# Layer norm outputs split between VectorE and ScalarE in a two-layer transformer kernel

**Profile.** The page is one execution under the profiler, slowest core; times in us unless marked ns, Lnnn a source line. Parts: engine busy times, 40 slices in busy tenths (PEclk is TensorE's granted clock), DMA queues, the critical chain, the costliest instruction groups (busy, mean ns, idle before and its releaser), DMA issues. The chain is left out here.

```text
span 453.7 us, 6884 instructions
## 1 busy us (share of the span) xinstructions
PE 402.9 (89%) x2410; PEld 251.1 (55%) x2416; DVE 337.7 (74%) x841; ACT 156.3 (34%) x235; POOL 139.1 (31%) x160
## 2 busy tenths in 40 slices
PE   7899879999999997999986999999878789867784
PEld 3476447745556555666554677775444357643343
DVE  4488328478545999859999768678895955699896
ACT  3466524423322111232263334332116343440331
POOL 4009900018700631524462642231212121011230
PEclk9999999589999998999999999999999969989899
DMA  8820000003212033222798940692000860000001
GB/s 275 251 68 1 7 4 1 2 0 117 93 48 71 0 93 92 94 92 94 166 212 130 158 148 3 99 170 34 1 0 30 134 94 3 1 1 4 20 14 58
DMA packets 33714, 32.69 MB, mean 72 GB/s; under 512 B 3876, under 2 KB 32784, under 8 KB 33680
## 3 DMA queue, kind: packets, MB, share of 16 engines
q1 hardware_dynamic: 31088, 28.99, 28.9%
q0 software_dynamic: 992, 1.68, 1.2%
q10 hardware_dynamic: 1600, 1.57, 1.1%
HBM read 28.04 MB, written 4.19 MB: 71 GB/s over the span
## 5 line engine op out<-in xcount | busy, mean ns | idle before, releaser
L920 PE MATMUL bank<-xnT,wexp 128*128 128x512 f32 x192 | 90.2, 608 | 0.0
L946 PE MATMUL bank<-wexp,wT 128*128 128x256 f32 x192 | 51.6, 393 | 5.2 <-DVE x L1537 5.2
L920 PEld LDWEIGHTS bank<-xnT,wexp 128*128 128x128 f32 x192 | 36.1, 194 | 36.2 <-issue 33.3
L1209 ACT ACTIVATE silu_sb<-bank 128x512 f32<-128x512 f32 x32 | 19.1, 597 | 86.9 <-PE bank L920 86.8
L1404 DVE TENSOR_SCALAR probs<-probs,hi 128x512 f32<-128x512 f32 x64 | 33.8, 580 | 15.9 <-ACT probs L1159 15.7
L946 PEld LDWEIGHTS bank<-wexp,wT 128*128 128x128 f32 x192 | 35.6, 194 | 15.7 <-issue 11.5
L608 POOL TENSOR_TENSOR mx_grid<-parts,bl 128x1024 bf16<-128x1024 fp8e4 x9 | 17.2, 1908 | 86.1 <-DVE parts L1736 86.1
L1159 ACT ACTIVATE probs<-bank 128x1024 f32<-128x1024 f32 x32 | 32.3, 1026 | 32.2 <-PE bank L832 32.2
L593 POOL TENSOR_TENSOR mxraw<-mxraw,mx_grid 128x512 f32<-128x512 f32 x12 | 15.3, 1272 | 79.9 <-DVE mx_grid L1571 79.9
L832 PE MATMUL bank<-qrep,krep 32*128 32x256 f32 x256 | 36.7, 424 | 1.8 <-issue 1.0
L832 PEld LDWEIGHTS bank<-qrep,krep 32*128 32x128 f32 x256 | 25.4, 200 | 13.6 <-issue 11.8
(11 more groups left out here) (276 smaller groups left out, 800.1 us busy)
## 6 DMA issues: line engine op xcount, KB each, us to landing
wexp<-in_L_ffn_W SPq DMA_DIRECT2D x28, 256.0 KB, 4.5
krep<-part_dram SPq DMA_DIRECT2D x32, 128.0 KB, 6.1
qrep<-part_dram SPq DMA_DIRECT2D x32, 128.0 KB, 4.9
wexp<-in_L_ffn_Wg SPq DMA_DIRECT2D x14, 256.0 KB, 4.4
part_dram<-parts POOLq DMA_DIRECT2D x4, 384.0 KB, 3.0
part_dram<-parts SPq DMA_DIRECT2D x4, 384.0 KB, 5.3
x<-in_x ACTq DMA_DIRECT2D x2, 512.0 KB, 7.3
ctx<-in_ctx SPq DMA_DIRECT2D x2, 512.0 KB, 7.1
```

Source lines behind the costliest of these rows:

```text
L920: mm = pe.matmul(bank[:, bk, :], lhs, rhs, start=(kk == 0 and q == 0), stop=(kk == KC - 1 and q == len(terms) - 1))
L946: mm = pe.matmul(bank[:, 2 + pair, D * t:D * t + D], hid[k % 2][m][:, col:col + P], wexp[:, k % WR, 2, m, :], start=(m == 0), stop=(m == 1))
L1209: act.activation(silu_sb[:, w % 2, :], bank[:, 0, :], ACT.Silu if direct else ACT.Tanh, scale=1.0 if direct else 0.5).then_inc(s["sigmoid_ ...
```

**Starting point.**

- median of 3 runs: 455.76 us (453.59 to 456.38)
- span of the profiled execution: 453.7 us, first to last instruction
- mean granted TensorE clock of it: 0.954
- TensorE (PE) busy: 402.9 us (89%), with fillers
- VectorE (DVE) busy: 337.7 us (74%)
- ScalarE (ACT) busy: 156.3 us (34%)
- GpSimd (POOL) busy: 139.1 us (31%)

**Task.**

```python
def _layernorm(x, axis=-1, eps=1e-05):
    m = jnp.mean(x, axis=axis, keepdims=True)
    v = jnp.var(x, axis=axis, keepdims=True)
    return (x - m) / jnp.sqrt(v + eps)

x = x + tanh(g_xattn[0]) * cross_attention(_layernorm(x), ctx_2048, mask, ...)
x = x + tanh(g_ffn[0])   * mixture_of_experts(_layernorm(x), ...)     # 7 routed, 3 taken, 1 shared
x = x + tanh(g_xattn[1]) * mlstm(_layernorm(x), ctx_2048, ctx_2048, ...)
x = x + tanh(g_ffn[1])   * mx_ffn(_layernorm(x), ...)                 # inputs in blocks of 32, quantised
```

**Change tried.** In `ln_out` VectorE writes the first two of the four tiles as before. It first computes `shift` = -mean * root for the other two, and ScalarE writes those as `root * x + shift`, with its activation Identity. Consumers wait for both counters, `normed` and `normed_act`. ScalarE's part stands where `ln_out` stands in the common list.

```diff
+        shift = sb("shift", [P, 2, TH // 2])
...
         def normed_by(k):
 
-            return TH * (ln_order.index(k) + 1)
+            return TH // 2 * (ln_order.index(k) + 1)
+
+        def wait_normed(eng, k):
+
+            eng.wait_ge(s["normed"], normed_by(k))
+            eng.wait_ge(s["normed_act"], normed_by(k))
...
-                    pe.wait_ge(s["normed"], normed_by(n))
+                    wait_normed(pe, n)
...
-                pe.wait_ge(s["normed"], normed_by(2 * use + n))
+                wait_normed(pe, 2 * use + n)
...
+            def ln_out(k):
+
+                i0, half = TH * (k % 2), TH // 2
+                act.wait_ge(s["ln_shift"], ln_order.index(k) + 1)
+                if k // 2 == 2:
+                    act.wait_ge(s["xt_turned"], 2 * (k % 2) + 2)
+                for t in range(half, TH):
+                    act.activation(tok[:, i0 + t, :], x[:, i0 + t, :], ACT.Identity, scale=ri[:, k, t:t + 1],
+                                   bias=shift[:, ln_order.index(k) % 2, t - half:t - half + 1]).then_inc(s["normed_act"], 1)
...
-                for i in range(i0, i0 + TH):
+                half = TH // 2
+                if ln_order.index(k) >= 2:
+                    wait_normed(v, ln_order[ln_order.index(k) - 2])
+                v.scalar_tensor_tensor(shift[:, ln_order.index(k) % 2, :], mv[:, i0 + half:i0 + TH, 0], -1.0, ri[:, k, half:TH], ALU.mult,
+                                       ALU.mult).then_inc(s["ln_shift"], 1)
+                for i in range(i0, i0 + half):
                     v.tensor_scalar(tok[:, i, :], x[:, i, :], mv[:, i, 0:1], ri[:, k, i - i0:i - i0 + 1], ALU.subtract,
                                     ALU.mult).then_inc(s["normed"], 1)
...
-                    v.wait_ge(s["normed"], normed_by(6 + q_half(k)))
+                    wait_normed(v, 6 + q_half(k))
```

More of the change, by code:

```diff
@@ L414, in flamingo_layers @@
             turned evacuated projected kmask_made key_rows0 key_rows1 query_rows0 query_rows1 v_projected v_placed
-            normed xt_turned xt_evacuated ck_stored cq_stored
+            normed normed_act ln_shift xt_turned xt_evacuated ck_stored cq_stored
             scores_done exp_done clamp_done pv_done pv_copied t1_done ctx_normed t2_done t2_copied
@@ L617, in _ @@
             seq.wait(k)
-            gp.wait_ge(s["normed"], NT)
+            wait_normed(gp, 0)
+            wait_normed(gp, 1)
             for i in range(TH):
@@ L1281, in gate_up @@
                 act.activation(sil2[:, y % 2, :], bank[:, 2 * (y % 2), :], ACT.Silu).then_inc(s["sil_done"], 1)
-            steps = dict(turn=turn, project=project, tanh=tanh, score=score, values_copy=values_copy, turn2_copy=turn2_copy,
+            steps = dict(turn=turn, ln_out=ln_out, project=project, tanh=tanh, score=score, values_copy=values_copy, turn2_copy=turn2_copy,
                          bias_turn=bias_turn, cell_values_copy=cell_values_copy, w_split=w_split, x_split=x_split, xt=xt, route=route,
```

**After the run.** Slower: a run takes 1.0% more time than it did.

The changed kernel is slower: 459.11 us as median of 15 runs beside 454.58 us for the kernel before (15 runs too, with the three of the table before among them), a ratio of 1.0103 (95% interval 1.0069 to 1.0138), or about 4.7 us (3.1 to 6.3). Ratios here leave out executions that took over 1.5% more than the fastest of the same kernel, so they differ a little from the ratios of the medians. The profiled execution of the changed kernel has a span of 456.5 us and a mean granted TensorE clock of 0.959. Its span is only 2.8 us longer than the one before, as it came to the last step of the last norm's inverse root 2.5 us earlier (410.15 us beside 412.67), at a mean granted clock of 0.97 up to there, beside 0.95.

A forecast was written before the change was run, and what follows sets the result against it. The prediction took the last norm to decide, through ScalarE's in-order list and the fillers before the next turn. It summed 455.8 + 6.3 + 0.9 + 1.5 - 0.4 to about 464 us and predicted 463.5 us, range 458 to 467.

The forecast's parts named there:

- ScalarE stops in its list, and a copy behind the norm pays: Last norm: ScalarE waits for VectorE's root, so the copy that ran from 403.33 us ends near 414.9.
- The fillers hand the delay on: TensorE after the last norm: 42 fillers behind the late down product end near 426 or 427; next turn 6 to 6.5 us later.
- With only serial work behind it: From the turn behind the fillers to the end: only serial work follows the turn's delay of 6 to 6.5 us.
- The first two norms cost about 1.4 us together: First norm: token turns about 0.9 us later, ScalarE's half following its copy; second: exponentials held back, an estimated 0.5 us.
- The third norm costs 1 us: Third norm: it holds exponentials back, an estimated 1 us.
- The norm before the first quantisation gives back about 0.4 us: Norm ahead of the first quantisation: sharing its writes saves about 0.4 us.
- The other norms, put at nothing: Remaining norms, beside a busy TensorE: sharing them changes the time by nothing.
- The way to the other side: Late down product and filler do not delay the turn; eight savings of 0.4 us leave 453 us; no separate chance given.

**Why the prediction had the right cause and sign and too large a size.**

The main cause of the slowdown is the place of the last norm in ScalarE's list. There ScalarE stops until VectorE has the root, in front of a copy whose input was ready about ten microseconds earlier; TensorE's down product waits for the copy, the 42 filler products stand behind the down product, and the turn on the critical chain stands behind the fillers. With VectorE writing all tiles as before and only a wait added at that place in ScalarE's list, until VectorE has written three of the last norm's four tiles, the ratio was 1.0107 (1.0068 to 1.0146), beside 1.0103 for the change. With all eight norms shared between the two engines and only ScalarE's last writes moved behind the copies it was 0.9966 (0.9928 to 1.0004).

**ScalarE stops in its list, and a copy behind the norm pays: right.** The copy started at 403.33 us before and at 411.54 us after, behind 10.93 us of idle time. The Trainium skill, "PSUM — Partial Sum Buffer", section "Engine vs sequencer instructions", says that ScalarE's queue is strictly first in, first out; the trace agrees, since the turn that the copy reads had ended at 400.77 us and the copy still ran only behind the norm's writes, at 411.54.

**The fillers hand the delay on: right.** Forecast was a turn 6 to 6.5 us later. From the last operation of the last norm's inverse root to the turn the trace has 7.6 us before and 14.3 us after, which is 6.7 us more. With 8 fillers in place of 42, and the copy still held, it was 7.6 us again and the ratio 0.9959 (0.9924 to 0.9994).

**"With only serial work behind it": this step failed.** The delay at the turn, 6 to 6.5 us in the forecast and 6.7 measured, was to reach the end undiminished. From the root to the end the kernel took 41.0 us before and 46.3 us after, so 5.3 us arrived and 1.4 us was given back right behind the turn. Before the change TensorE had been idle for 2.94 us when the turn came; the turn itself still had the full clock, but the products after it ran at a granted clock of 0.51. After the change the late fillers ran up to the turn, and the products after it ran at 1.00. The first line is before, the second after; PEclk stands behind the five busy times:

```profile
422.30:425.30 3.00, 3.00 (x9) 1.11 (x9) 2.54 (x4) 0.60 (x1) 1.43 (x1) 0.51 0.07 24
```

```profile
426.21:428.21 2.00, 2.00 (x11) 1.03 (x12) 0.30 (x1) 0.66 (x2) 0.00 (x0) 1.00 0.00 0
```

In 3 us at the lower level nine products ran, in 2 us at the full one eleven. From the turn to VectorE's next block maximum (`mam`), which needs those products, it was 6.40 us before and 5.02 us after:

```profile
420.26 0.62 PE L1077 MATMUL bank<-identb,mx_grid 128*128 128x128 bf16 x8 [2.94 <-POOL mx_grid L608]
...
426.66 1.22 DVE L1545 TENSOR_REDUCE mam<-wexp 128x32 f32<-128x1024 f32 x1
```

```profile
424.49 0.61 PE L1084 MATMUL bank<-identb,mx_grid 128*128 128x128 bf16 x8
...
429.51 1.22 DVE L1567 TENSOR_REDUCE mam<-wexp 128x32 f32<-128x1024 f32 x1
```

The traces of all eight kernels run here part in the same way: where TensorE had been idle for 2.71 to 2.94 us before the turn (four traces) this stretch took 6.05 to 7.14 us, and where it had been idle for 0.45 us or not at all (four traces) 5.02 to 5.14 us. From that maximum to the end every one of the eight took 26.99 or 27.00 us, so the rest of the way was serial work as forecast. With 8 fillers and the copy still held, the turn was not late and the products after it had the full clock: root to end 39.7 us, 1.3 us less than before the change. The prediction had counted the lower clock only for the first fillers. There it was right: after 7.66 us without work TensorE was granted 0.50 for its next 4 us, and the fillers took 10.37 us in place of 9.23.

**The first two norms cost about 1.4 us together: right at the ninth exponential, the first norm's part only roughly shown.** In the three kernels that share both and had no low-clock spell before it, the ninth exponential came 1.16 to 1.48 us later than before the change. From the first exponential to the ninth they took 16.68 to 16.78 us, and the kernel before 16.25, which is about the 0.5 us forecast for the second norm. The first norm's part is less sure: the first exponential came 0.73 to 1.03 us later, but also 0.08 and 0.51 us later in two kernels in which VectorE wrote all of this norm. Whether the delay reaches the end is not shown: with the first three norms shared and no other the ratio was 1.0030 (0.9994 to 1.0065).

**The third norm costs 1 us: wrong.** It costs nothing that shows. From the twentieth exponential to VectorE's first reading of the router's logits, two kernels with this norm shared took 12.63 and 12.78 us and two without it 12.78 and 12.78 us, each with 9.7 to 10.4 us of it at the lower clock. The forecast took it that the norm would hold exponentials back. It had none to hold: the two that stand behind it in ScalarE's list ran at 82.85 and 84.56 us before the change, after the norm's last write had ended at 81.73.

**The norm before the first quantisation gives back about 0.4 us: nearly right.** From the last expert's silu to the copy of the first quantised turn it was 11.88 us with that norm unshared, in four traces, and 11.30 to 11.31 us shared, in four traces: 0.57 us.

**The other norms, put at nothing: right as far as shown.** From the 26th exponential to the last expert's silu, a stretch with the fourth and fifth norm in it, one trace with both shared took 220.05 us and three with neither 220.36 to 220.76, all with 6.8 us at the lower clock. The seventh, behind the first quantised turn, took nothing of the 0.57 us back: VectorE's third block maximum came 37.04 us after that silu in the four traces with neither this norm nor the one before it shared, and 36.45 us after it in the four with both.

With the terms at their measured sizes the sum is 5.3 + 1.4 + 0 - 0.6 = 6.1 us in place of the 8.3 of the forecast's sum; the runs give 4.7 us, from 3.1 to 6.3. The rest of 1.4 us lies within the interval, and no run here assigns it. A further 1.2 us of the miss in the time itself (463.5 us forecast, 459.11 measured) comes from the start: the forecast added to 455.76 us, the median of three runs of the kernel before, and that of fifteen is 454.58.

**The way to the other side**, that the late fillers would not hold up the turn, is refuted for the 42 fillers of this kernel; with 8 they did not hold it up.

**What to carry to other kernels.**

Before work is handed to an idle engine, look at what stands behind that place in the engine's list and how far ahead of time it used to run: the price of the hand-over here was the loss of that lead, and the idle share of the engine (34% busy before) said nothing of it. Fillers were harmless here only while something later than they were ended the wait in front of the next real product; once their start was held back they were real work on the chain, and their number had to follow their start: 8 that ended 0.45 us before the turn gave the full clock behind it and no delay. Where the place is wrong and not the work, the new operation can be moved a few steps down the list: with ScalarE's last writes behind the copies the loss was gone (ratio 0.9966, 0.9928 to 1.0004), though a gain is not shown.

**What was not expected of the hardware.**

A filler that ran too long also did some good, as the products after it had the full clock (1.00 beside 0.51) and returned 1.4 us of 6.7. And the same instructions, in a stretch that the change in the last norm does not touch, differed by 6 us between two profiled executions, 36.54 and 42.50 us, at granted clocks of 0.96 and 0.80: on this kernel a term of 1 or 2 us is read from a stretch of the trace, not from one total.
